# First layer's attention outputs: values stationary in column halves, and inverse sums that ScalarE spreads and TensorE turns

**Profile.** How to read it: one execution, slowest core, us unless ns; L and a number is a source line. 1 busy time by engine, 2 the same in 40 slices (tenths; PEclk the granted TensorE clock), 3 DMA queues, 4 the chain that set the end, 5 groups by cost and what they waited for, 6 DMA issues and landing times.

```text
span 2002.6 us, 50235 instructions
## 1 busy us (share of the span) xinstructions
PE 1728.7 (86%) x14101; PEld 1416.7 (71%) x14102; DVE 1483.6 (74%) x4613; ACT 1226.2 (61%) x4663; POOL 958.7 (48%) x1737
## 2 busy tenths in 40 slices
PE   3999999999999376898999999999999898498980
PEld 2888888888887364777777777777777777366650
DVE  1667777777777325898898888898988887566657
ACT  2666666666665135888887887887888787222220
POOL 2233434334333225565665565566566553256661
PEclk9999999999999588999999999999999998699995
DMA  6300000000000114000000000000000000011114
GB/s 196 63 9 16 13 12 15 11 13 15 10 15 9 43 34 136 11 10 17 15 11 12 14 12 11 14 12 11 14 14 9 14 9 7 22 44 51 49 44 126
DMA packets 76586, 58.32 MB, mean 29 GB/s; under 512 B 20928, under 2 KB 68192, under 8 KB 76256
## 3 DMA queue, kind: packets, MB, share of 16 engines
q1 hardware_dynamic: 55280, 33.11, 6.1%
q0 software_dynamic: 8448, 17.35, 3.7%
q10 hardware_dynamic: 12784, 6.94, 1.2%
HBM read 35.83 MB, written 19.44 MB: 28 GB/s over the span
## 4 chain that ended last, share of the span: by engine, by line
PE 57%; POOL 12%; issue 10%; DVE 10%; DMA 5%; ACT 3%; ACTq 1%; DVEq 1%; POOLq 0%; SPq 0%
PE bank L1801 13%; PE bank L1832 6%; PE bank L1876 6%; POOL r_norm L706 5%; PE bank L2027 5%; DMA picked<-rows_out,picked_row 4%; PE bank L1862 3%; PE bank L2214 3%; PE bank L1889 3%; PE bank L2226 3%; PE bank L1838 3%; PE bank L2070 2%; DVE probs L1453 2%; ACT probs L968 2%; PE bank L2102 2%
## 5 line engine op out<-in xcount | busy, mean ns | idle before, releaser
L968 ACT ACTIVATE probs<-probs,neg_top 128x130 f32<-128x130 f32 (+1 forms) x1024 | 397.4, 406 | 3.4 <-DVE neg_top L1461 2.2
L1801 PE MATMUL bank<-ident,probs 128*128 128x128 f32 x1624 | 246.0, 287 | 63.6 <-DVE null_pT L1097 23.6
L1801 PEld LDWEIGHTS bank<-ident,probs 128*128 128x128 f32 x1624 | 199.2, 149 | 110.7 <-issue 72.2
L968 ACT ACTIVATION_READ_ACCUMULATOR probs<-probs,neg_top 128x1 f32 x1024 | 209.3, 204 | 0.0
L1097 DVE COPY pT<-bank 128x512 f32<-128x512 f32 (+2 forms) x272 | 153.3, 564 | 66.6 <-PE bank L1801 63.6
L706 POOL TENSOR_TENSOR r_norm<-norm,minus_half 128x32 f32<-128x32 f32 x32 | 173.9, 5436 | 40.5 <-DVE norm L1408 40.5
L863 ACT ACTIVATE probs<-bank,neg_top 128x128 f32<-128x128 f32 x512 | 180.4, 383 | 0.0
L851 ACT ACTIVATE pT<-bank 128x512 f32<-128x512 f32 x192 | 114.4, 596 | 67.6 <-PE bank L1801 66.9
L2070 PEld LDWEIGHTS bank<-v,pT 128*128 128x128 f32 x1024 | 128.1, 197 | 35.0 <-issue 21.0
L2027 PE MATMUL bank<-d_wkv,xT 128*128 128x512 f32 x256 | 146.5, 657 | 6.5 <-ACT xT L851 6.5
L1801 PE MATMUL bank<-ident,o 128*128 128x128 f32 x832 | 135.2, 281 | 18.6 <-issue 15.1
(11 more groups left out here) (342 smaller groups left out, 4970.8 us busy)
## 6 DMA issues: line engine op xcount, KB each, us to landing
f_w<-in_L_ffn_W SPq DMA_DIRECT2D x32, 256.0 KB, 5.3
probs<-lists SPq DMA_DIRECT2D x72, 64.5 KB, 1.8
f_w<-results_of ACTq DMA_DIRECT2D x16, 256.0 KB, 3.7
ctx_in<-in_ctx SPq DMA_DIRECT2D x64, 48.0 KB, 1.8
xin<-in_x SPq DMA_DIRECT2D x32, 64.0 KB, 1.8
rows_in<-t_b SPq DMA_DIRECT2D x1, 2048.0 KB, 12.4
xin<-X SPq DMA_DIRECT2D x32, 64.0 KB, 2.1
t_b<-in_L_ffn_b SPq DMA_DIRECT2D x1, 2048.0 KB, 10.2
```

The source lines that it names most:

```text
L968: done = nc.scalar.activation(probs[:, unit % 2, k, first:], sims[:, unit % 2, k, first:], ACT.Exp, bias=neg_top[:, unit, k:k + 1], accum_ ...
L1801: return nc.tensor.transpose(out, src, ident[0:k, 0:k])
```

**Old kernel.**

| what | value |
|---|---|
| median of 3 runs | 2013.68 us (2011.41 to 2016.79) |
| the profiled execution's own time | 2004.39 us |
| its span in the profile | 2002.6 us |
| TensorE (PE) busy | 1728.7 us, 86% |
| VectorE (DVE) busy | 1483.6 us, 74% |
| ScalarE (ACT) busy | 1226.2 us, 61% |
| GpSimd (POOL) busy | 958.7 us, 48% |
| mean granted TensorE clock, share of full speed | 0.941 |

**Task.**

```python
q = split_heads(x @ w_q)
k = split_heads(x @ w_k)
v = split_heads(x @ w_v)
attn = jnp.einsum('bnqd,bnkd->bnqk', q, k) * HEAD_DIM ** (-0.5)
attn = jax.nn.softmax(attn, axis=-1)
o = jnp.einsum('bnqk,bnkd->bnqd', attn, v)
o = o.transpose(0, 2, 1, 3).reshape(x.shape[0], x.shape[1], NUM_HEADS * HEAD_DIM)
y = o @ w_proj + b_proj + x
...
```

**Patch.** The matmuls of the attention outputs swap their operands. The values of a head (128 keys by 64) are now stationary and the turned probabilities stream, so that the outputs come out turned already, even heads in partitions 0 to 63 and odd heads in 64 to 127. The transposes of the outputs fall away. The inverse sums now have to lie along the columns: VectorE takes the reciprocals earlier, ScalarE spreads them over 64 columns for each head (`a_inv_spread`), TensorE turns the spread tile with four transposes for each group (`a_inv_turn`), ScalarE copies them out of PSUM (`a_inv_copy`), and VectorE multiplies the outputs by them straight into `oT`. The banks and the orders of the engines follow. Semaphores of the layer norms are now shared by both layers, since the new ones need room; the same waits stand where they stood.

```diff
@@ -228,6 +228,8 @@
         row_sum = sb("row_sum", 128, 4, UNIT)
         inv_sum = sb("inv_sum", 128, 4, UNIT)
         o = sb("o", 128, UNROLL, INNER)
+        a_wide = [o[:, 0, g * BANK:(g + 1) * BANK] for g in range(2)]
+        a_inv = [o[:, 1, g * BANK:(g + 1) * BANK] for g in range(2)]
         oT = sb("oT", 128, UNROLL, CHUNKS, T)
         x_bias, x_beta = sb("x_bias", 128, UNROLL, D), sb("x_beta", 128, UNROLL, D)
         y = sb("y", 128, UNROLL, D)
...
@@ -414,10 +414,10 @@
 
 
         SETUP = BankUse([0] * BANKS, ["wvT", "wtT", "b1T"], 1)
-        A_ORDER = [(4, "O1", -1), (0, "xT", 1), (5, "OT0", -1), (2, "tT", 0), (3, "cT", 1), (0, "qk0", 1),
-                   (7, "OT1", -1), (4, "S10", 0), (2, "S11", 0), (5, "Y", -1), (6, "v0", 0), (7, "P00", 0),
-                   (1, "P01", 0), (5, "C", -4), (0, "qk2", 1), (7, "tnr", -1), (3, "qk3", 1), (1, "qk1", 1), (5, "x2T", -2),
-                   (4, "O0", 0), (6, "x1T", -1), (7, "v1", 0), (2, "vT", -1), (3, "tn", 0), (4, "P10", 0),
+        A_ORDER = [(2, "R1", -1), (4, "OT1", -1), (0, "xT", 1), (2, "tT", 0), (3, "cT", 1), (0, "qk0", 1),
+                   (4, "S10", 0), (2, "S11", 0), (5, "Y", -1), (6, "v0", 0), (7, "P00", 0),
+                   (1, "P01", 0), (5, "C", -4), (0, "qk2", 1), (7, "tnr", -1), (3, "qk3", 1), (1, "qk1", 1), (7, "R0", 0), (5, "x2T", -2),
+                   (4, "OT0", 0), (6, "x1T", -1), (7, "v1", 0), (2, "vT", -1), (3, "tn", 0), (4, "P10", 0),
                    (5, "P11", 0), (3, "D", -1), (7, "L", -2), (6, "S00", 1), (1, "S01", 1)]
         AQ = Skewed(SETUP.after, A_ORDER, 2, -4)
 
...
@@ -877,8 +877,19 @@
             def a_p_copy(s, g):
                 copy(AQ, f"P{g}0", s, pT[:, g, 0, :], lambda b: b[:, :])
 
-            def a_o_copy(s):
-                copy(AQ, "OT0", s, oT[:, 0, 0:4, :], lambda b: b[:, :].rearrange("p (c t) -> p c t", c=4))
+            def a_inv_spread(s, g):
+
+                act.wait_ge(a_inv_ready[g], s.times(1, 1))
+                if s.start > 0:
+                    read(act, AQ, f"R{g}", Seq(s.start - 1, s.reg))
+                nc.scalar.activation(a_wide[g].rearrange("p (j a d) -> p j a d", j=4, a=2),
+                                     inv_sum[:, g, :].rearrange("p (a j) -> p j a", a=2).unsqueeze(3).broadcast_to([128, 4, 2, HD]),
+                                     ACT.Copy).then_inc(a_wide_ready[g], 1)
+
+            def a_inv_copy(s, g):
+                if s.start > 0:
+                    taken(act, AQ, f"OT{g}", Seq(s.start - 1, s.reg))
+                copy(AQ, f"R{g}", s, a_inv[g], lambda b: b[:, :])
 
             def a_v_copy(s):
                 copy(AQ, "v0", s, v[:, s.parity, 0:BANK], lambda b: b[:, :])
...
@@ -918,9 +930,9 @@
 
             def a_half(h):
                 a_qk_copy(h(0), 2)
+                a_inv_copy(h(-1), 1)
                 a_x_turned(h(1))
                 ctx_side(h(0))
-                a_o_copy(h(-1))
                 route_exp(h(-3))
                 a_ctx_turned(h(1))
                 a_qk_copy(h(1), 0)
@@ -929,14 +941,17 @@
                 a_v_copy(h(0))
                 a_p_copy(h(0), 0)
                 a_exps(h(0), 1, 0)
+                a_inv_spread(h(0), 0)
                 ctx_norm_row(h(-1))
                 a_exps(h(0), 1, 1)
                 a_qk_copy(h(1), 3)
+                a_inv_copy(h(0), 0)
                 x2_turned(h(-2))
                 x1_turned(h(-1))
                 a_qk_copy(h(1), 1)
                 x1_side(h(-1))
                 a_p_copy(h(0), 1)
+                a_inv_spread(h(0), 1)
 
             act.wait_ge(c_weights, 16 * 8)
             AQ.run(act, a_half)
@@ -1098,13 +1113,14 @@
 
             def a_variance(s, kind, src):
 
-                a_links_stats[kind](dve, s, nc.vector.bn_stats(d_stats[:, kind, :], src))
+                nc.vector.bn_stats(d_stats[:, kind, :], src).then_inc(stats_ready[kind], 1)
+                dve.wait_ge(stats_ready[kind], s.times(1, 1))
                 nc.vector.memset(wait_here[:], 0.0)
-                nc.vector.bn_aggr(d_mean_var[:, kind, :], d_stats[:, kind, :]).then_inc(a_var_ready[kind], 1)
+                nc.vector.bn_aggr(d_mean_var[:, kind, :], d_stats[:, kind, :]).then_inc(var_ready[kind], 1)
 
             def a_normalise(s, kind, out, src):
-                dve.wait_ge(a_var_ready[kind], s.times(1, 1))
-                dve.wait_ge(a_rstd_ready[kind], s.times(1, 1))
+                dve.wait_ge(var_ready[kind], s.times(1, 1))
+                dve.wait_ge(rstd_ready[kind], s.times(1, 1))
                 return nc.vector.tensor_scalar(out, src, d_mean_var[:, kind, 0:1], d_rstd[:, kind:kind + 1],
                                                ALU.subtract, ALU.mult)
 
@@ -1119,19 +1135,19 @@
 
             def a_outputs(s, g):
 
+                b = read(dve, AQ, f"OT{g}", s)
+                taken(dve, AQ, f"R{g}", s)
+                drained(AQ, f"OT{g}", nc.vector.tensor_tensor(
+                    oT[:, 0, 4 * g:4 * g + 4, :], b[:, :].rearrange("p (c t) -> p c t", c=4), a_inv[g].rearrange("p (c t) -> p c t", c=4),
+                    ALU.mult))
+
+            def a_inverses(s, g):
+
                 for par in range(2):
                     taken(dve, AQ, f"S{g}{par}", s)
-                links_inv[g](dve, s, nc.vector.reciprocal(inv_sum[:, g, :], row_sum[:, g, :]))
-                b = read(dve, AQ, f"O{g}", s)
-                done = nc.vector.tensor_tensor(
-                    o[:, 0, g * BANK:(g + 1) * BANK].rearrange("p (j a d) -> p j a d", j=4, a=2),
-                    b[:, :].rearrange("p (j a d) -> p j a d", j=4, a=2),
-                    inv_sum[:, g, :].rearrange("p (a j) -> p j a", a=2).unsqueeze(3).broadcast_to([128, 4, 2, HD]),
-                    ALU.mult)
-                drained(AQ, f"O{g}", done)
-
-            def a_o_copy(s):
-                copy(AQ, "OT1", s, oT[:, 0, 4:8, :], lambda b: b[:, :].rearrange("p (c t) -> p c t", c=4))
+                if s.start > 0:
+                    dve.wait_ge(a_wide_ready[g], s.times(1))
+                nc.vector.reciprocal(inv_sum[:, g, :], row_sum[:, g, :]).then_inc(a_inv_ready[g], 1)
 
             def a_v_copy(s):
                 copy(AQ, "v1", s, v[:, s.parity, BANK:2 * BANK], lambda b: b[:, :])
...
@@ -1269,6 +1284,7 @@
                 x2_norm(h(-2))
                 a_choose(h(-3), 5)
                 a_list_rows(h(-4), 0)
+                a_inverses(h(0), 0)
                 a_p_copy(h(0), 0)
                 a_list_rows(h(-4), 1)
                 y_norm(h(-1))
@@ -1279,6 +1295,7 @@
                 a_list_rows(h(-4), 3)
                 a_v_copy(h(0))
                 x1_norm2(h(-1))
+                a_inverses(h(0), 1)
                 a_p_copy(h(0), 1)
                 a_list_rows(h(-4), 4)
                 a_route_logits(h(-2))
...
@@ -1871,17 +1888,19 @@
                 filled(AQ, f"P{g}{par}", done)
 
             def a_outputs(s, g):
-                b = fill(pe, AQ, f"O{g}", s, [f"P{g}0", f"P{g}1", f"v{g}"])
+                b = fill(pe, AQ, f"OT{g}", s, [f"P{g}0", f"P{g}1", f"v{g}"])
                 for h in range(UNIT):
-                    done = nc.tensor.matmul(b[:, h * HD:(h + 1) * HD], pT[:, g, h % 2, (h // 2) * T:(h // 2 + 1) * T],
-                                            v[:, s.parity, (UNIT * g + h) * HD:(UNIT * g + h + 1) * HD], start=True, stop=True)
-                filled(AQ, f"O{g}", done)
-
-            def a_o_turn(s, g):
-                b = fill(pe, AQ, f"OT{g}", s, [f"O{g}"])
+                    done = nc.tensor.matmul(b[HD * (h % 2):HD * (h % 2) + HD, (h // 2) * T:(h // 2 + 1) * T],
+                                            v[:, s.parity, (UNIT * g + h) * HD:(UNIT * g + h + 1) * HD],
+                                            pT[:, g, h % 2, (h // 2) * T:(h // 2 + 1) * T], start=True, stop=True)
+                filled(AQ, f"OT{g}", done)
+
+            def a_inv_turn(s, g):
+                pe.wait_ge(a_wide_ready[g], s.times(1, 1))
+                b = fill(pe, AQ, f"R{g}", s)
                 for c in range(4):
-                    done = turn(b[:, c * T:(c + 1) * T], o[:, 0, (4 * g + c) * 128:(4 * g + c + 1) * 128], 128)
-                filled(AQ, f"OT{g}", done)
+                    done = turn(b[:, c * T:(c + 1) * T], a_wide[g][:, c * 128:(c + 1) * 128], 128)
+                filled(AQ, f"R{g}", done)
 
             def a_project(s):
                 b = fill(pe, AQ, "Y", s, ["OT0", "OT1"])
...
@@ -1929,13 +1948,12 @@
             places = staged(places)
 
             def a_half(h):
+                a_inv_turn(h(-1), 1)
                 a_outputs(h(-1), 1)
                 a_x_turn(h(1))
-                a_o_turn(h(-1), 0)
                 ctx_side(h(0))
                 a_ctx_turn(h(1))
                 a_qk(h(1), 0)
-                a_o_turn(h(-1), 1)
                 a_scores(h(0), 1)
                 a_project(h(-1))
                 a_v(h(0), 0)
@@ -1946,6 +1964,7 @@
                 ctx_norm_row(h(-1))
                 a_qk(h(1), 3)
```

(49 more changed lines are left out.)

**Forecast.** The prediction took TensorE to bound the first layer. Saving 0.75 us a group, 1.5 us a sequence, gave 48 us, less a few us for margin, fill and drain: about 46 us, hence 1968 us, range 1952 to 1990.

**Outcome.** Slower: a run takes 2.4% more time than it did.

The changed kernel took 2062.48 us (median of 4 runs, 2053.22 to 2066.49), the kernel before 2012.8 us (4 runs): a ratio of 1.0237, with a 95% interval of 1.02 to 1.0274. It is slower by about 50 us, where 46 us less was forecast. The profiled execution took 2053.22 us with a span of 2051.5 us.

The account below looks back on a forecast made before the run.

Parts of the forecast that it names:

- 46 us less: Whole kernel: 48 us saved in the first layer, less a few us for a shrinking margin, fill and drain.
- the strongest case against: First layer: column halves don't overlap, ScalarE work and turned inverses add 0.4 us wait a sequence; 2026 us; slower 0.05.
- column halves would run beside each other: First layer's attention outputs: even and odd heads overlap on TensorE, a group falling from 1.90 to 1.15 us.
- From 48: First layer: 0.75 us saved a group, 1.5 us for each of thirty-two sequences, 48 us in all.
- a margin that shrinks to nearly nothing: First layer: next scores wait for VectorE's second-group multiplication behind cosine work; a few us subtracted, with fill and drain.
- 17.8 us for a sequence: First layer: the 570 us from 70 to 640 us, shared among thirty-two sequences.
- right that it would not bound the stage: First layer: ScalarE's added work fits its 3.33 us idle gap, and the scores between should hide the second group's spread.
- 1.7 was forecast: First layer, ScalarE: loses one copy of 0.58 us and gains four like it, net about 1.7 us a sequence.

**Why the prediction was wrong.**

**The main cause lies outside the stage that the prediction looked at.** The changed kernel is slower because VectorE's loop in the second layer waits for its own code: a loop of 12 turns jumps back to its top eleven times, and each jump waits 5.2 us in the mean (57.0 us in all). That makes the stage 71.5 us longer, about half of it as more idle time of TensorE (34 us) and half as matmuls that take longer (38 us) at a mean granted clock of 0.92 in place of 0.97. The computation of this stage did not change. What changed is that VectorE's code ahead of the loop became 8 instructions shorter and its body 2 longer (275 to 277). Moving the code forward by 24 instructions, with the whole change in place, brought the time from 2062.5 to 1991.3 us and the long waits to none. Moving the code of the kernel before by 117 instructions, with nothing of the change, brought the same eleven waits (51.3 us) and 2081.1 us. Moving the changed kernel's code by 128 left the waits in place (55.3 us, 2059.7 us in one run). The shared semaphores of the layer norms are not the cause: they are in the kernel of 1991.3 us.

The traces show the code being loaded. With waits, the queue that loads instructions moved 92 or 93 packets of 8 KB, 0.75 MB; without them 36 or 37. In the kernel before, none moved from 960 to 1600 us, while the loop turned. In each of the 33 long waits of the three kernels that have them exactly two packets begin. The Trainium skill states in "Runtime: NRT & Kernel Launch", section "Instruction fetch mechanics", that a taken branch whose target isn't in the window of code held by the engine "forces a DMA fetch of the target page before execution can continue"; the waits at the jump back, with packets inside them, agree. The same section of the Trainium skill puts a block at 16 KiB, 256 instructions. By that ratio a packet of 8 KB is 128 instructions, and moving the code by 128 would have put it half a block further. The waits stayed, and the queue's packets are of 8 KB, so the runs fit blocks of 128 instructions better, without settling it.

Not shown is which rule decides whether the loop's top has to be loaded again. One guess is that three blocks stay at hand during a loop and four do not: a body of 275 to 277 instructions touches three or four, by where it begins. But counted from the engine's first instruction, with blocks of 128, all five bodies touch three, for a fourth takes a place of 108 or more, and they begin at 60 to 87. The guess holds only if blocks begin at other places than this count says. It also leaves open why about five packets move in each turn, more than a body can touch.

**The step that failed is a missing one.** The sum went over the first stage alone and took the rest of the time as given. The change in the code of a later loop was visible in the change and was not priced: the copies of the turned outputs fall away ahead of it, and the second layer's wait values, which now count on from the first layer's, take more register instructions inside it. The range's upper end, 1990 us, and the strongest case against, waits inside the first stage, both lack it: the first stage ended 22 us earlier, and the loop's 71.5 us made a loss of it.

**The outputs' matmuls: the right size, and the mechanism only in part.** The prediction took a group of 16 instructions from 1.90 to 1.15 us, 1.5 us a sequence, because column halves would run beside each other as row halves do in the scores. A group measured 1.09 us. From start to next start the two groups of a sequence went from 1.84 and 1.73 to 1.03 each, 1.52 us together. With the heads ordered so that the halves do not alternate a group takes 1.51 us, so alternation gives 0.97 us of the 1.52. The other 0.55 us come with the 64-column form itself, for which the prediction had no term: that the sum of the two met its 1.5 us was luck.

**From 48 to 20 us: what the stage gave back.** A sequence fell from 19.09 to 18.51 us (mean from start to start, 200 to 580 us), 0.58 us rather than 1.5, and the first stage ended 20 to 22 us earlier. The prediction subtracted 2 us for what it called a margin that shrinks to nearly nothing. The prediction's 17.8 us for a sequence divided a stretch of 570 us by 32 and was too short, but its sum did not use it. Two terms were mis-sized:

- The next scores share a PSUM bank with the second group's outputs and wait until VectorE has multiplied these, behind the cosine step. The four pairs of q and k matmuls ahead of them took 0.94 us to the next start before and 1.45 after, 0.51 us a sequence. With VectorE's cosine step made 0.75 us shorter (120 of 128 cosines left undivided), on top of the 24 instructions that remove the long waits, the stretch took 1.01 us, a sequence 18.07 us and the kernel 13.3 us less than with the 24 instructions alone. The prediction named this chain but did not add it up.
- The instructions of TensorE around the two groups became slower. The transpose behind the first group went from 0.11 us to the next start to 0.26, the one ahead of the second from 0.11 to 0.20, the one behind it from 0.12 to 0.29, and the values' matmul after that from 0.95 to 1.05: 0.51 us a sequence. The Trainium skill says in "TensorEngine Tiling (Array Packing)", section "Key Properties", that a change of tiling mode drains TensorE. All four steps agree in direction, but this can be at most a part of it: with the heads ordered so that the halves do not alternate, the forms change at the same places, and 0.22 us of the 0.51 are gone (0.17 and 0.95 us for the last two). The cause of those 0.22 us is open. -1.52 + 0.51 + 0.51 = -0.50 us, and the inverse turns, 0.06 us shorter together than the turns of the outputs were, leave 0.02 us to the -0.58.

**ScalarE: right that it would not bound the stage.** It took on its extra work, 324 to 387 us of busy time from 100 to 600 us, about 2.0 us a sequence where 1.7 was forecast, and from 150 to 550 us no wait of TensorE is put down to it.

Without the misplaced loop the change is worth 1.1% (ratio 0.9891, 0.9842 to 0.994), in the direction of the forecast and at two fifths to half of its size (19 to 22 us of 46).

**What to carry to other kernels.**

An engine's loop body of a few hundred instructions has a place in the code, and any edit ahead of it or in it moves that place. Before a change is judged by its total time, compare the packets of the instruction queue and look for waits on "issue" at the top of each loop; if they appear, move the code with a few idle instructions before you drop the change (24 removed the waits here, 128 did not). With an engine at 100% of a stage, a saving on it has to be followed round the loop: add up the other engines' chains between the same two events, since the slack that they had is what the saving uses up first.

**What the runs showed of the hardware.**

- A jump to the top of a loop whose code has to be loaded again cost VectorE 4.7 to 5.2 us in the mean (51.3, 55.3 and 57.0 us over 11 jumps), with two packets of 8 KB beginning inside each wait. In the changed kernel the stage took 71.5 us more for 57.0 us of waits.
- Whether it is paid changed between a body that begins at place 63 and one that begins at place 71, modulo 128 instructions. If four blocks of 128 is what makes the loop miss, 20 of the 128 places are bad for a body of 277 (an estimate, from 277 = 2 x 128 + 21); where these places lie is open.
- Float32 matmuls with 64 stationary and 128 streamed columns took 0.064 us an instruction with alternating column halves and 0.094 without, against 0.11 us for 128 stationary and 64 streamed columns, from start to next start in groups of 16.
